# Second cross attention of a two-layer decoder on one Trainium2 core: six bank-wide products of a rotation become two three-bank operations

## The chip, the cores and the metric

The kernel runs on one core of a Trainium2 chip, in one launch. The metric is the device time in microseconds (us); lower is better. The kernel before took 2346.61 us (median of 3 runs, 2343.43 to 2349.24). Engines are named as in the profile: PE is TensorE (PEld its weight loads), DVE is VectorE, ACT is ScalarE, POOL is GpSimd.

## The reference

Two decoder layers, each of self attention, cross attention and feed forward, with a residual and a layer norm behind each. The change lies in the second layer's cross attention: 4 batches of 512 queries, 64 keys, 16 heads. Cut to what matters (names shortened):

```python
q_big = einsum('bshk,hkq->bshq', (x @ Wq.T).reshape(B, S, H, 128), w_kc_q)       # 384 wide
q_big = q_big * cos_q + rotate_half(q_big) * sin_q                                # the rotation
kv_r  = rope(ctx)                                                                 # 64 keys, 128 wide
q_r   = einsum('bshq,hqr->bhsr', q_big, W_qr)
k_r   = einsum('bld,hdr->bhlr', kv_r, W_kr)
attn  = softmax(einsum('bhsr,bhlr->bhsl', q_r, k_r))
ctx_c = einsum('bhsl,bld->bhsd', attn, kv_r)
out   = einsum('bhsd,hkd->bhsk', ctx_c, w_kc_kv).reshape(B, S, H * 128) @ Wo.T
```

`rotate_half` swaps the halves of the 384 elements and turns the sign of one. The kernel folds `W_qr` and `k_r` into one matrix (`e_g`), so the scores are `e_g` times the rotated `q_big`.

## The kernel before

The stage works in units. A unit is a pair of heads `hp` (8 of them) and a batch `b` (4), so there are 32 units, `u = 4 * hp + b`, and each holds two heads `a`. A rotation is numbered `n = 2 * u + a`; there are 64. Every engine runs a program of its own, written by hand in a fixed order, and they meet only at semaphores. `hp = 0` is written out, and a loop runs over the others.

What a unit asks of each engine, in order:

- **PE**: at `b == 0` the keys; the queries of both heads (`query`, 24 matmuls into banks 4 and 5); the scores of the unit before (`scores(u - 1)`, line 1745, 6 pairs of f32 matmuls); `big(hp, b, 0)`, the 384-wide query of head 0: 12 matmuls, 3 for each of 4 banks in the order 0, 3, 1, 2 (lines 120 to 122); `keys_side`, which makes `e_g`; `back(u - 2)`; `big(hp, b, 1)` into the same 4 banks; `turn(u - 1)`.
- **DVE**: low halves of the queries (`eq_lo`, line 1924); the end of the softmax of `u - 2` (lines 1966 to 1968); `rotate(u, 0)`; `low` (line 1947); one weight item's low half (`ew_lo`, line 1683, from `e_raw` and `ew_hi`, both in SBUF); `rotate(u, 1)`; `centre(u - 1)` (lines 1956 and 1959).
- **ACT**: high halves, copies, and `exps(u - 1)` as the last step of a unit, which waits for `centre(u - 1)`. The queries' high halves of the next unit come behind it, and at `b == 0` the keys' high halves too.
- **POOL**: two adds for each rotation (line 1695), 128 in all, and nothing else in this stage.

A rotation takes banks 0 to 3. The 384-wide query lies there in blocks of 128 rows, which the weights order so that the partner of the block in bank `c` lies in bank `3 - c`. For each `c` of 3 DVE multiplies bank `c` by `e_cos[c]` into `e_p[a][c]` (line 1933) and bank `3 - c` by `e_sin[2 - c]` into `e_t2[c]` (line 1939; the trace calls that tile `e_t`). The three sums `e_p += e_t2` are parted: POOL makes those of `c = 0` and `c = 1`, DVE that of `c = 2` (line 1942). Each of the three reads two tiles of SBUF and no bank; each product reads one bank and one tile of SBUF.

`e_rot` counts the 7 DVE operations of a rotation, and three kinds of wait read it. POOL starts sum 0 when product pair 0 is done (count 2) and sum 1 at count 4. PE may write banks 0 and 3 of the next `big` at count 2, and banks 1 and 2 at count 6. `scores(u)` waits for all 7 of both rotations, for both of POOL's sums of each (`e_pd`) and for `e_g`. `e_t2` is one buffer: a product into it waits for the sum of the rotation before.

Of the kernel before, what the change touches and what calls it, by code (L numbers as in the profile page):

```python
# [7 lines left out]
ALU = mybir.AluOpType  # L8
# [56 lines left out]
def build(nc, io):  # L65
# [4 lines left out]
    def at(name, kb, shape, dtype):  # L70

        return nc.alloc_sbuf_tensor_at(name, [P] + list(shape), dtype, offset=ORIGIN + int(kb * KB))

    def sem(name):
        return ctx.enter_context(nc.semaphore(name))

    with ctx:
# [24 lines left out]
        banks = ctx.enter_context(nc.psum_tensor("banks", [P, 8, 512], F32))  # L102
# [15 lines left out]
        def mm3(pe, out, w_hi, w_lo, x_hi, x_lo, start, stop):  # L118

            nc.tensor.matmul(out, w_hi, x_hi, start=start, stop=False)  # L120
            nc.tensor.matmul(out, w_hi, x_lo, start=False, stop=False)  # L121
            return nc.tensor.matmul(out, w_lo, x_hi, start=False, stop=stop)  # L122

        def above(n, least):

            return not isinstance(n, int) or n >= least
# [1457 lines left out]

        PAIRS = HEADS // 2
        QC = 3
        ROT = 2 * QC + 1
        ITEM = 640
        W_Q, W_KCQ, W_QR, W_KR = 0, 1024, 2048, 2432
        e_raw = at("e_raw", 66, [2, ITEM], F32)  # L1590
        e_cos = at("e_cos", 71, [QC, S], F32)
        e_sin = at("e_sin", 77, [QC, S], F32)
# [15 lines left out]
        e_p = at("e_p", 162, [2, QC, S], F32)  # L1608
        e_t2 = at("e_t2", 174, [QC, S], F32)
# [19 lines left out]
        e_rot = sem("e_rot")  # L1629
        e_pd = sem("e_pd")  # L1630
# [22 lines left out]
        def weights(slot, part, first, width):  # L1653

            w = (ew_hi, ew_lo)[part]
            return w[:, slot, :, :].rearrange("p q n -> p (q n)")[:, first:first + width]
# [30 lines left out]
        def pool_e(pool):  # L1687
            pool.wait_ge(d_proj, 1)
            nc.gpsimd.memset(kr_hi[:, :, :, :], 0.0).then_inc(e_zeroed, 1)
            nc.gpsimd.memset(kr_lo[:, :, :, :], 0.0).then_inc(e_zeroed, 1)  # L1690

            def add(n, a):
                for c in range(QC - 1):
                    pool.wait_ge(e_rot, ROT * n + 2 * c + 2)
                    nc.gpsimd.tensor_tensor(e_p[:, a, c, :], e_p[:, a, c, :], e_t2[:, c, :], ALU.add)\  # L1695
                        .then_inc(e_pd, 1)

            with pool.Fori(0, PAIRS * B) as u:
                for a in range(2):
                    add(2 * u + a, a)  # L1700

        def tensor_e(pe):
# [15 lines left out]
            def big(hp, b, a):  # L1718
                n = 2 * (B * hp + b) + a
                pe.wait_ge(e_qlo, n + 1)  # L1720
                for c in (0, 3, 1, 2):
                    if above(n, 1) and c in (0, 1):
                        pe.wait_ge(e_rot, ROT * (n - 1) + (2, 2 * QC)[c])
                    first = W_KCQ + a * 4 * P + c * P
                    last = mm3(pe, banks[:, c, :], weights(hp % 2, 0, first, P), weights(hp % 2, 1, first, P),
                               eq_hi[:, a, :], eq_lo[:, a, :], True, True)
                last.then_inc(e_big, 1)
# [9 lines left out]
            def scores(u):  # L1737
                pe.wait_ge(e_pd, 2 * (QC - 1) * (u + 1))
                pe.wait_ge(e_rot, ROT * 2 * (u + 1))
                pe.wait_ge(e_gd, u + 1)  # L1740
# [23 lines left out]
            def unit(hp, b):  # L1764
                u = B * hp + b
                later = [not isinstance(u, int) or u >= n for n in range(4)]
                if b == 0:
                    pe.wait_ge(e_wlo, 4 * (hp + 1))
                    keys(hp)
                if later[1]:  # L1770
                    pe.wait_ge(e_gd, u)
                query(hp, b, 0)
                if later[3]:
                    pe.wait_ge(e_ptlo, u - 2)
                query(hp, b, 1)
                if b == 0:
                    pe.wait_ge(e_krlo, 2 * (hp + 1))
                if later[1]:
                    scores(u - 1)
                big(hp, b, 0)  # L1780
                keys_side(hp, b)
                if later[2]:
                    pe.wait_ge(e_qlo, 2 * u + 2)
                    back(u - 2)
                big(hp, b, 1)
                if later[1]:
                    turn(u - 1)
# [47 lines left out]
        def scalar_e(act):  # L1835
# [20 lines left out]
            def high(hp, b):  # L1856
                act.wait_ge(e_back, B * hp + b + 1)
                act.nop(nofuse=True)
                nc.scalar.copy(ept[:, b, 0, hp, :], banks[:, 5, :]).then_inc(e_pthi, 1)
# [34 lines left out]
            high(PAIRS - 1, B - 1)  # L1894
            act.wait_ge(e_rot, ROT * 2 * PAIRS * B)
            for g in range(HEADS // 4):
# [16 lines left out]
        def vector_e(vec, step):  # L1913
# [13 lines left out]
            def rotate(u, a):  # L1927
                n = 2 * u + a
                vec.wait_ge(e_big, n + 1)
                if not isinstance(u, int) or u:  # L1930
                    vec.wait_ge(e_s, u)
                for c in range(QC):
                    nc.vector.tensor_tensor(e_p[:, a, c, :], banks[:, c, :], e_cos[:, c, :], ALU.mult).then_inc(e_rot, 1)  # L1933
                    if above(n, 1):
                        if c < QC - 1:
                            vec.wait_ge(e_pd, (QC - 1) * (n - 1) + c + 1)
                        else:
                            vec.wait_ge(e_rot, ROT * n)
                    nc.vector.tensor_tensor(e_t2[:, c, :], banks[:, QC - c, :], e_sin[:, QC - 1 - c, :], ALU.mult)\  # L1939
                        .then_inc(e_rot, 1)  # L1940
                vec.wait_ge(e_rot, ROT * n + 2 * QC)
                nc.vector.tensor_tensor(e_p[:, a, QC - 1, :], e_p[:, a, QC - 1, :], e_t2[:, QC - 1, :], ALU.add)\
                    .then_inc(e_rot, 1)

            def low(hp, b):
                vec.wait_ge(e_pthi, B * hp + b + 1)
# [24 lines left out]
            def unit(hp, b):  # L1971
                u = B * hp + b
                later = [not isinstance(u, int) or u >= n for n in range(3)]
                if b == 0:
                    keys(hp)
                query(u, 0)
                query(u, 1)
                if later[2]:
                    scale(u - 2)
                rotate(u, 0)  # L1980
                if later[2]:
                    low(*ago(hp, b, 2))
                vector_item(vec, hp + 1, b)
                rotate(u, 1)
                if later[1]:
                    centre(u - 1)
# [792 lines left out]
```

## Time and profile before

| | us |
|---|---|
| median of 3 runs | 2346.61 |
| lowest, highest | 2343.43, 2349.24 |
| the profiled execution, its own time | 2344.24 |
| its span, first to last instruction | 2342.4 |
| PE busy over the span | 1902.7 (81%) |
| DVE busy | 1448.6 (62%) |
| ACT busy | 795.4 (34%) |
| POOL busy | 615.6 (26%) |
| first and last start of a rotation's product | 1314.1, 1850.1 |

The profile is one execution. A span of 2342.4 us lies in a run of 2344.24 us, so 1.8 us lie around it. The stage of the change fills about 537 us of it. There the timeline lists instructions by their start, with their length, and in brackets how long the engine had been idle and who released it. DVE operations follow one another with starts closer than their lengths, and PE's matmuls overlap, so a distance between starts says what an operation costs the engine, and its length when its result is there.

### The profile page before, as it was taken

Reading aid. Unit: us, or ns where it says so; the run is one execution under the profiler, and the core shown is the slowest. Engines: PE = TensorE matmul, PEld = TensorE weight load, DVE = VectorE, ACT = ScalarE, POOL = GpSimd, SP = SyncE. Lnnn points to the kernel's source line nnn. Section 1 sums busy time; section 2 is a strip of 40 time slices with the busy share of each in tenths; the row PEclk is TensorE's granted clock in tenths of the full one; section 3 lists DMA queues with packets and bytes.
Section 4 is the critical chain, followed back from the end, with each engine's and each line's share of the span. In section 5 each row is a group of like instructions: output and inputs, shape, how many; then the busy total and the mean of one; then the engine's idle time right before and its main releaser. Section 6 shows DMA issues by size and latency. Waiting matters only on the chain.

```text
span 2342.4 us, 33213 instructions
## 1 busy us (share of the span) xinstructions
PE 1902.7 (81%) x10980; PEld 944.2 (40%) x10980; DVE 1448.6 (62%) x2353; ACT 795.4 (34%) x1215; POOL 615.6 (26%) x432
## 2 busy tenths in 40 slices
PE   7997666589999965899997788888888768659980
PEld 3444433344344432555553333344433334335540
DVE  4568667765652363566665688888888744443327
ACT  3334344443233321544443322222222231323432
POOL 3101000039970013222221232232322200134433
PEclk9998898789999976999999999999999889759995
DMA  6322012213430000000020100000000111523325
GB/s 262 108 72 77 1 36 72 72 65 125 172 134 0 0 0 14 21 22 15 20 64 2 34 18 22 17 22 17 22 17 17 37 56 40 200 68 108 111 88 194
DMA packets 51576, 143.09 MB, mean 61 GB/s; under 512 B 8031, under 2 KB 15071, under 8 KB 47264
## 3 DMA queue, kind: packets, MB, share of 16 engines
q1 hardware_dynamic: 45248, 123.28, 15.3%
q0 software_dynamic: 6240, 18.62, 2.5%
q8 instruction: 57, 0.93, 0.2%
q14 instruction: 31, 0.25, 0.0%
HBM read 106.22 MB, written 31.20 MB: 59 GB/s over the span
## 4 chain that ended last, share of the span: by engine, by line
PE 48%; issue 24%; DVE 14%; POOL 7%; ACT 4%; DMA 2%; SPq 1%; DVEq 1%; POOLq 0%; ACTq 0%
PE banks L120 8%; PE banks L122 8%; PE banks L121 8%; POOL e_p L1695 5%; PE banks L938 4%; PE banks L940 4%; PE banks L1320 2%; PE banks L949 2%; PE banks L951 2%; DVE bn_raw L147 1%; PE banks L1286 1%; PE banks L1824 1%; DVE sm_max L594 1%; DVE d_nmax L1501 1%; DVE xn L163 1%
## 5 line engine op out<-in xcount | busy, mean ns | idle before, releaser
L1695 POOL TENSOR_TENSOR e_p<-e_p,e_t 128x512 f32<-128x512 f32 x128 | 159.9, 1271 | 396.4 <-DVE e_t L1939 396.4
L938 PE MATMUL banks<-xT_hi,wc 128*128 (+1 forms) x512 | 194.4, 380 | 0.4 <-ACTq L990 0.4
L940 PE MATMUL banks<-xT_lo,wc 128*128 (+1 forms) x512 | 194.3, 380 | 0.0
L1933 DVE TENSOR_TENSOR e_p<-banks,e_cos 128x512 f32<-128x512 f32 x192 | 130.4, 679 | 47.2 <-PE banks L122 47.0
L120 PE MATMUL banks<-eq_hi,ew_hi 128*128 128x512 f16 x256 | 97.9, 383 | 45.0 <-DVE e_t L1939 45.0
L1000 DVE SCALAR_TENSOR_TENSOR c_hid<-banks,tern,c_silu 128x512 f32<-128x512 f32 x64 | 48.4, 757 | 137.5 <-PE banks L940 137.4
L1939 DVE TENSOR_TENSOR e_t<-banks,e_sin 128x512 f32<-128x512 f32 x192 | 129.8, 676 | 0.0
L1501 DVE TENSOR_REDUCE d_nmax<-banks 128x1 f32<-128x384 f32 (+1 forms) x192 | 87.5, 501 | 51.7 <-PE banks L1288 51.6
L1854 ACT ACTIVATE e_sm<-e_sm 128x512 f32<-128x512 f32 x32 | 20.1, 629 | 284.1 <-DVE e_sm L1959 284.1
L1745 PE MATMUL banks<-e_p,e_g 128*64 128x512 f32 x384 | 92.0, 615 | 20.1 <-DVE kr_lo L1918 15.6
L1006 DVE TENSOR_TENSOR ch_lo<-c_hid,ch_hi 128x512 f16<-128x512 f32 x64 | 80.3, 1254 | 43.8 <-ACT ch_hi L988 43.8
L949 PE MATMUL banks<-wc,ch_hi 128*128 (+1 forms) x256 | 98.1, 383 | 6.2 <-DVE ch_lo L1006 6.2
L1434 ACT ACTIVATE d_prob<-banks 128x512 f32<-128x512 f32 x160 | 92.9, 596 | 29.5 <-PE banks L1302 25.9
L951 PE MATMUL banks<-wc,ch_lo 128*128 (+1 forms) x256 | 98.0, 383 | 0.0
L120 PE MATMUL banks<-xT_hi,ew_hi 128*128 128x512 f16 x256 | 97.7, 382 | 0.0
L121 PE MATMUL banks<-xT_lo,ew_hi 128*128 128x512 f16 x256 | 97.5, 381 | 0.0
L122 PE MATMUL banks<-xT_hi,ew_lo 128*128 128x512 f16 x256 | 97.5, 381 | 0.0
L227 POOL COPY resid<-xn 128x512 f32 x24 | 17.8, 740 | 302.5 <-DVE xn L163 302.5
L122 PE MATMUL banks<-eq_hi,ew_lo 128*128 128x512 f16 x256 | 97.0, 379 | 0.0
L121 PE MATMUL banks<-eq_lo,ew_hi 128*128 128x512 f16 x256 | 97.0, 379 | 0.0
L214 PE MATMUL banks<-ident,xn 128*128 128x128 f32 x256 | 52.6, 369 | 47.4 <-DVE xn L163 47.3
L1286 PE MATMUL banks<-d_ks,d_qs 128*128 (+4 forms) x256 | 69.9, 314 | 22.1 <-DVE d_nmax L1501 8.7
(384 smaller groups left out, 5006.0 us busy)
## 6 DMA issues: line engine op xcount, KB each, us to landing
raw<-wc SPq DMA_DIRECT2D x24, 1024.0 KB, 5.0
e_raw<-we SPq DMA_DIRECT2D x48, 320.0 KB, 2.9
p_raw<-wf SPq DMA_DIRECT2D x16, 768.0 KB, 5.6
wsplit<-p_cut SPq DMA_DIRECT2D x16, 768.0 KB, 4.0
f_w<-wsplit SPq DMA_DIRECT2D x16, 768.0 KB, 6.5
f_back<-ybuf SPq DMA_DIRECT2D x8, 1024.0 KB, 13.0
xT_raw<-xT SPq DMA_DIRECT2D x4, 1024.0 KB, 16.3
wa_raw<-wa SPq DMA_DIRECT2D x4, 1024.0 KB, 10.2
```

What stands on the lines that cost most here:

```text
L120: nc.tensor.matmul(out, w_hi, x_hi, start=start, stop=False)
L121: nc.tensor.matmul(out, w_hi, x_lo, start=False, stop=False)
L122: return nc.tensor.matmul(out, w_lo, x_hi, start=False, stop=stop)
L938: nc.tensor.matmul(out, wc[:, KC * w + k, bass.ts(e, P)], xT_hi[:, k, bass.ts(b, S)], start=k == 0, stop=False)
L940: last = nc.tensor.matmul(out, wc[:, KC * w + k, bass.ts(e, P)], xT_lo[:, k, bass.ts(b, S)], start=False, stop=k == KC - 1)
L949: nc.tensor.matmul(banks[:, 4 + t, :], ch_hi[:, j % 2, bass.ts(t, P)], wc[:, 8 + q, bass.ts(j, D)], start=first, stop=False)
L951: last = nc.tensor.matmul(banks[:, 4 + t, :], ch_lo[:, j % 2, bass.ts(t, P)], wc[:, 8 + q, bass.ts(j, D)], start=False, stop=final)
L1286: nc.tensor.matmul(banks[:, 2 + i % 2, first:first + n], d_qs[:, 4 * m + 2 * (i // 5) + a, bass.ts(t, P)], d_ks[:, b % 2, KV - 1, 0:n], st ...
L1501: last = nc.vector.tensor_reduce(d_nmax[:, t, pair + a:pair + a + 1], bank[:, first:first + (t + 1) * P], AX.X, ALU.max, negate=True)
L1695: nc.gpsimd.tensor_tensor(e_p[:, a, c, :], e_p[:, a, c, :], e_t2[:, c, :], ALU.add)\
L1933: nc.vector.tensor_tensor(e_p[:, a, c, :], banks[:, c, :], e_cos[:, c, :], ALU.mult).then_inc(e_rot, 1)
L1939: nc.vector.tensor_tensor(e_t2[:, c, :], banks[:, QC - c, :], e_sin[:, QC - 1 - c, :], ALU.mult)\
```

## The change

One rotation's three cosine products become one operation over banks 0 to 2, and its three sine products another over banks 1 to 3. `e_rot` now counts 3 operations for each rotation: cosine, sine, DVE's own sum. The blocks of `e_t2` lie in reverse order, and the sums take them so.

```diff
-        ROT = 2 * QC + 1
+        ROT = 3
...
             def add(n, a):
                 for c in range(QC - 1):
-                    pool.wait_ge(e_rot, ROT * n + 2 * c + 2)
-                    nc.gpsimd.tensor_tensor(e_p[:, a, c, :], e_p[:, a, c, :], e_t2[:, c, :], ALU.add)\
+                    pool.wait_ge(e_rot, ROT * n + 2)
+                    nc.gpsimd.tensor_tensor(e_p[:, a, c, :], e_p[:, a, c, :], e_t2[:, QC - 1 - c, :], ALU.add)\
                         .then_inc(e_pd, 1)
...
                 for c in (0, 3, 1, 2):
-                    if above(n, 1) and c in (0, 1):
-                        pe.wait_ge(e_rot, ROT * (n - 1) + (2, 2 * QC)[c])
+                    if above(n, 1) and c in (0, 3):
+                        pe.wait_ge(e_rot, ROT * (n - 1) + (1 if c == 0 else 2))
...
-                for c in range(QC):
-                    nc.vector.tensor_tensor(e_p[:, a, c, :], banks[:, c, :], e_cos[:, c, :], ALU.mult).then_inc(e_rot, 1)
-                    if above(n, 1):
-                        if c < QC - 1:
-                            vec.wait_ge(e_pd, (QC - 1) * (n - 1) + c + 1)
-                        else:
-                            vec.wait_ge(e_rot, ROT * n)
-                    nc.vector.tensor_tensor(e_t2[:, c, :], banks[:, QC - c, :], e_sin[:, QC - 1 - c, :], ALU.mult)\
-                        .then_inc(e_rot, 1)
-                vec.wait_ge(e_rot, ROT * n + 2 * QC)
-                nc.vector.tensor_tensor(e_p[:, a, QC - 1, :], e_p[:, a, QC - 1, :], e_t2[:, QC - 1, :], ALU.add)\
-                    .then_inc(e_rot, 1)
+                nc.vector.tensor_tensor(e_p[:, a, :, :], banks[:, 0:QC, :], e_cos[:, :, :], ALU.mult).then_inc(e_rot, 1)
+                if above(n, 1):
+                    vec.wait_ge(e_pd, (QC - 1) * n)
+                    vec.wait_ge(e_rot, ROT * n)
+                nc.vector.tensor_tensor(e_t2[:, :, :], banks[:, 1:QC + 1, :], e_sin[:, :, :], ALU.mult).then_inc(e_rot, 1)
+                vec.wait_ge(e_rot, ROT * n + 2)
+                nc.vector.tensor_tensor(e_p[:, a, QC - 1, :], e_p[:, a, QC - 1, :], e_t2[:, 0, :], ALU.add).then_inc(e_rot, 1)
```

On DVE a rotation of the first units reads so, before (-) and now (+); line 1683 is the weight item that follows the first rotation of a unit:

```order
-L1933 TENSOR_TENSOR e_p<-banks,e_cos 128x512 [waits e_big]
-L1939 TENSOR_TENSOR e_t_155<-banks,e_sin 128x512 [waits e_pd]
-L1933 TENSOR_TENSOR e_p<-banks,e_cos 128x512
-L1939 TENSOR_TENSOR e_t_155<-banks,e_sin 128x512 [waits e_pd]
-L1933 TENSOR_TENSOR e_p<-banks,e_cos 128x512
-L1939 TENSOR_TENSOR e_t_155<-banks,e_sin 128x512 [waits e_rot]
-L1942 TENSOR_TENSOR e_p<-e_p,e_t_155 128x512 [waits e_rot]
+L1932 TENSOR_TENSOR e_p<-banks,e_cos 128x1536 [waits e_big]
+L1936 TENSOR_TENSOR e_t_155<-banks,e_sin 128x1536 [waits e_rot,e_pd]
+L1938 TENSOR_TENSOR e_p<-e_p,e_t_155 128x512 [waits e_rot]
```

Seven operations became three, and DVE's own sum still comes last, behind its wait for the last product.

On PE, within the 12 matmuls of a `big`, the second wait for `e_rot` stands three matmuls earlier:

```order
 L122 MATMUL banks<-eq_hi,ew_lo 128x512
+L120 MATMUL banks<-eq_hi,ew_hi 128x512 [waits e_rot]
+L121 MATMUL banks<-eq_lo,ew_hi 128x512
+L122 MATMUL banks<-eq_hi,ew_lo 128x512
 L120 MATMUL banks<-eq_hi,ew_hi 128x512
-L121 MATMUL banks<-eq_lo,ew_hi 128x512
-L122 MATMUL banks<-eq_hi,ew_lo 128x512
-L120 MATMUL banks<-eq_hi,ew_hi 128x512 [waits e_rot]
 L121 MATMUL banks<-eq_lo,ew_hi 128x512
```

It was ahead of the third group of three (bank 1) and is now ahead of the second (bank 3), so nine matmuls stand behind it where six did.

On POOL the two sums of a rotation had a wait each, for two different counts, and now have the same count to wait for:

```order
-L1695 TENSOR_TENSOR e_p<-e_p,e_t_155 128x512 [waits e_rot]
-L1694 REGISTER_ALU
-L1695 TENSOR_TENSOR e_p<-e_p,e_t_155 128x512 [waits e_rot]
+L1695 TENSOR_TENSOR e_p<-e_p,e_t_155 128x512 [waits e_rot] x2
```

Both now start behind the sine operation, at the same event as DVE's own sum.

## Rows read from the trace of the kernel before

**Rows 1.** Busy time by stretch: a unit, and one followed by b == 0.

```profile
core 0: us, PE busy (x) PEld busy (x) DVE busy (x) ACT busy (x) POOL busy (x), PEclk, DMA share, GB/s
1600.82:1617.10 16.28, 14.92 (x79) 6.66 (x78) 13.98 (x24) 3.90 (x7) 5.00 (x4) 1.00 0.06 20
1633.38:1652.88 19.50, 15.49 (x82) 7.05 (x81) 16.79 (x29) 4.66 (x9) 4.99 (x4) 1.00 0.06 17
```

**Rows 2.** Timeline of a unit, 1600 to 1618 us, first half: first rotation.

```profile
1600.82 0.39 PE L120 MATMUL banks<-eq_hi,ew_hi 128*128 128x512 f16 x1
...
1603.21 0.38 PE L122 MATMUL banks<-eq_hi,ew_lo 128*128 128x512 f16 x1
...
1603.62 0.69 DVE L1933 TENSOR_TENSOR e_p<-banks,e_cos 128x512 f32<-128x512 f32 x1 [0.94 <-PE banks L122]
...
1604.23 0.68 DVE L1939 TENSOR_TENSOR e_t<-banks,e_sin 128x512 f32<-128x512 f32 x1
...
1604.97 0.39 PE L120 MATMUL banks<-eq_hi,ew_hi 128*128 128x512 f16 x1 [0.44 <-DVE e_t L1939]
...
1604.99 2.50 POOL L1695 TENSOR_TENSOR e_p<-e_p,e_t 128x512 f32<-128x512 f32 x2 [8.21 <-DVE e_t L1939]
...
1606.62 0.68 DVE L1939 TENSOR_TENSOR e_t<-banks,e_sin 128x512 f32<-128x512 f32 x1
1607.34 0.70 DVE L1942 TENSOR_TENSOR e_p<-e_p,e_t 128x512 f32<-128x512 f32 x1
...
1607.36 0.39 PE L120 MATMUL banks<-eq_hi,ew_hi 128*128 128x512 f16 x1 [0.92 <-DVE e_t L1939]
```

**Rows 3.** The same timeline, second half: second rotation and scores.

```profile
1608.45 0.38 PE L122 MATMUL banks<-eq_hi,ew_lo 128*128 128x512 f16 x1
...
1608.57 0.81 DVE L1683 SCALAR_TENSOR_TENSOR ew_lo<-e_raw,ew_hi 128x640 f32 x1
...
1609.30 0.68 DVE L1933 TENSOR_TENSOR e_p<-banks,e_cos 128x512 f32<-128x512 f32 x1
...
1610.65 2.50 POOL L1695 TENSOR_TENSOR e_p<-e_p,e_t 128x512 f32<-128x512 f32 x2 [3.16 <-DVE e_t L1939]
...
1613.62 0.68 DVE L1956 TENSOR_REDUCE sm_max<-banks 128x8 f32<-128x512 f32 x1
...
1614.38 2.79 PE L1745 MATMUL banks<-e_p,e_g 128*64 128x512 f32 x12
...
1617.10 0.39 PE L120 MATMUL banks<-eq_hi,ew_hi 128*128 128x512 f16 x1
```

**Rows 4.** Waits of PE, 1330 to 1850 us: in total, times, longest.

```profile
PE banks L120 <- DVE e_t L1939: 43.2, 62, 1.0
```

**Rows 5.** Timeline of PE, the scores computed within a unit of b == 0.

```profile
1650.15 2.80 PE L1745 MATMUL banks<-e_p,e_g 128*64 128x512 f32 x12 [2.24 <-DVE kr_lo L1918]
1652.88 0.39 PE L120 MATMUL banks<-eq_hi,ew_hi 128*128 128x512 f16 x1
```

**Rows 6.** Timeline of PE, the scores of the last unit.

```profile
1851.62 5.39 PE L1745 MATMUL banks<-e_p,e_g 128*64 128x512 f32 x12 [4.53 <-POOL e_p L1695]
```

**Rows 7.** Groups of DVE by form: count, busy us and mean ns by width.

```profile
L1933 DVE TENSOR_TENSOR e_p<-banks,e_cos 128x512 f32<-128x512 f32 x192 | 130.4, 679 | 47.2 <-PE banks L122 47.0
...
L849 DVE TENSOR_TENSOR pt_lo<-banks,pt_hi 128x1024 f16<-128x1024 f32 x16 | 19.5, 1221 | 19.2 <-ACT pt_hi L743 19.2
...
L1488 DVE TENSOR_TENSOR d_ks<-d_rot,dr_hi 32x2560 f16<-32x2560 f32 x2 | 5.6, 2817 | 12.2 <-ACT dr_hi L1413 12.2
```

**Rows 8.** Timelines of POOL and DVE in a layer norm: POOL starts first.

```profile
883.35 1.40 POOL L229 TENSOR_TENSOR resid<-xn,bias_d 128x512 f32 x1 [2.39 <-DVE xn L163]
...
883.65 1.64 DVE L167 TENSOR_TENSOR resid<-xn,bias_d 128x512 f32 x1
```

**Rows 9.** Timelines in the first feed forward: DVE starts first; then line 2165 as a whole.

```profile
569.37 0.69 DVE L1006 TENSOR_TENSOR ch_lo<-c_hid,ch_hi 128x512 f16<-128x512 f32 x1 [0.68 <-ACT ch_hi L988]
...
569.42 3.60 POOL L2165 TENSOR_TENSOR p_cut<-p_raw,p_cut 128x1536 f16<-128x1536 f32 x1
...
L2165 POOL TENSOR_TENSOR p_cut<-p_raw,p_cut x16: 3096/3103/3595, 551.1 to 688.6; 128x1536 f16<-128x1536 f32 x16
```

## The prediction

> **What bounds the kernel now.** I went from coarse to fine: busy time by stretch, the timeline of one unit, the waits, then rows elsewhere that price what this stage doesn't show. A usual unit lasts 16.28 us, with PE busy 14.92 and DVE 13.98 at the full granted clock of 1.00 (2.4 GHz); one followed by a unit of `b == 0` lasts 19.50 [rows 1]. Both engines are nearly full, so the order of their hand-overs decides. I count on a unit clock that starts with the first matmul of `big(hp, b, 0)` (1600.82 is 0) and ends with the next one's (16.28) [rows 2, 3].
>
> On that clock the first rotation starts at 2.80, 0.41 after the start of the last of the 12 matmuls (1603.21) [rows 2]. PE then stops twice for it, 0.44 and 0.92 us: at 4.15, 0.06 after the first sine product's end (1604.23 + 0.68), and at 6.54, 0.06 after the third's (1606.62 + 0.68 is 6.48 on the clock) [rows 2]. Such stops add up to 43.2 us [rows 4]. The last matmul of `big(hp, b, 1)` starts at 7.63, the second rotation at 8.48, POOL's second pair of sums runs from 9.83 to 12.33, and DVE starts `centre` at 12.80 [rows 3]. PE turns and computes the queries meanwhile, and goes into the scores at 13.56 with no wait; the next unit starts 2.72 later [rows 3]. So in a usual unit **PE sets the pace**, POOL has 1.2 us to spare, and the stops for banks are part of the path. Only where `b == 0` follows does the path run through DVE: the scores wait 2.24 us for the keys' low half and start at 16.77 (1650.15 - 1633.38) [rows 1, 5]. It hangs on `centre`, then ACT. There are 31 hand-overs: 24 usual, 7 into `b == 0`.
>
> **The DVE operations.** Products 512 wide take 0.68 and start 0.60 apart [rows 2, 7]. None of 1536 exists. 1024 wide from two banks takes 1.22, 2560 wide takes 2.82 [rows 7]. One more 512 costs 0.54 by the first two, 0.53 by the last two, so I take 1.76 (bounds: 1.60, three times 0.53 with no fixed part at all, and 1.88, three starts 0.60 apart with nothing saved). The next may start 0.08 before it ends, as now. Two take 2 x 1.76 - 0.08 = **3.44** from start to end, where six took 3.68 (6.48 - 2.80). The sine operation of the first rotation ends at 6.24 instead of 6.48: DVE gains 0.24 for each rotation, 15 us over 64.
>
> **PE's stops.** Bank 0 comes free at 2.80 + 1.76, so the first stop ends at 4.62 instead of 4.15. The second stop is now ahead of bank 3 and ends at 6.30, 0.24 earlier than 6.54, but nine matmuls stand behind it instead of six, and three cost 3 x 0.215 = 0.65 (six took 7.63 - 6.54 = 1.09 from first to last start). The last one starts at 8.04, **0.41 later**. That alone lengthens a usual unit by 0.41: the early release of two banks, which let PE work under the rotation, is gone.
>
> **POOL's sums.** They started 0.08 after the first sine product (1604.91 to 1604.99) [rows 2]. Both now start 0.08 after the whole sine operation, and all their 2.50 us follow it. Today the second pair ends at 12.33, only 0.17 behind the last sine product (8.48 + 3.68 = 12.16).
>
> **The SBUF port, the term that decides.** POOL's first sum and DVE's own now start at the same event: DVE 0.04 after it (1607.30 to 1607.34), POOL 0.08 after [rows 2]. Both read two SBUF tiles. Elsewhere such a pair doesn't run side by side. Where POOL was 0.30 ahead, a DVE sum of this size took 1.64 instead of 0.69: it ran as if started at 883.65 + 0.95 = 884.60, 0.15 before POOL's record ends at 884.75 [rows 8]. Where DVE was 0.05 ahead, DVE took its 0.69 and POOL 3.60 instead of 3.10 [rows 9]. Here DVE is 0.04 to 0.05 ahead, nearest to the second case. So I take DVE's 0.70 unchanged and POOL's first sum held by 0.51 (the 0.50, plus 0.01 for starting that much closer). The Trainium skill, SBUF — State Buffer, Who interferes with whom, says that the two block each other for a whole instruction, and that the order of issue decides who waits; by that rule alone the order here gives the same forecast, and rows 8 and 9 agree with it.
>
> A second clash follows. `ew_lo` also reads two SBUF tiles. It starts 1.27 after the last sine product (1608.57 - 1607.30) [rows 3], today when POOL is idle. POOL's held first sum will end at 0.08 + 0.51 + 1.27 = 1.86 after the sine's end, so `ew_lo` runs as if started at 1.71, **0.44 late**. The second rotation followed the last sine product by 2.00 and now by 2.44: 6.24 + 2.44 = 8.68. PE's data would be there at 8.04 + 0.41 = 8.45, so DVE sets it. POOL's second sum, held by `ew_lo` in turn, ends near 6.24 + 3.7 = 9.9, before the second sine operation overwrites `e_t2` at 8.68 + 1.68 = 10.36. That has 0.4 us of cover and costs nothing.
>
> Second rotation: sine done at 8.68 + 3.44 = 12.12, POOL starts at 12.20 and is done at 12.20 + 0.51 + 2.50 = 15.21. I let the scores start at 15.29. PE would be there at 13.56 + 0.41 = 13.97, so it waits 1.3 for POOL. Against 13.56 that is **1.73 more for each usual unit**, 24 x 1.73 = 41.5 us. `centre` starts 0.64 after the last sine product today (12.80 - 12.16) and so at 12.76 instead of 12.80: the 7 hand-overs into `b == 0` don't move (the keys' chain at 16.77 also covers POOL's 15.21). In the last unit the scores follow at once on the last sum: today DVE's own, 12.90 (in the first rotation it ends 1607.34 + 0.70 - 1603.62 = 4.42 after the start [rows 2], and 8.48 + 4.42 is 12.90), then POOL's, 15.21: 2.3 us more, once. SP's queue and ACT have nothing moved.
>
> **Sum.** 41.5 + 0 + 2.3 = 43.8. The profiled execution took 2344.24 (span 2342.4 and 1.8 around it), which gives 2388; its time is 2.4 under the median of the runs, so I forecast **2390 us**, 1.9% slower. Of a product's length, both rotations carry it on this path: with 1.60 it is 0.64 less for each unit (2375), with 1.88 it is 0.48 more (2402).
>
> **Rivals.**
>
> *POOL gets the port first* (20%). The lead is 0.045 us; were DVE to ask for the port later in its instruction than POOL, 0.05 would not be enough. For it: the lead is barely inside what rows 9 show. Then DVE's sum runs as if started 1.20 after the sine's end, 1.16 late, POOL's second sum is held by about 0.45, and `ew_lo` by 0.45. Second rotation at 6.24 + 2.00 + 1.16 + 0.45 = 9.85, sine done 13.29, POOL done at 13.29 + 0.08 + 2.50 + 0.45 = 16.32, scores 16.40: 2.84 more, 24 x 2.84 = 68. `centre` at 13.29 + 0.64 + 1.16 = 15.09, 2.29 late, 7 x 2.29 = 16. With 3.4 for the end: 88, so 2434. PE would then wait 5.1 us ahead of the scores of `b == 0`. After 4.53 us of waiting in the last unit the same matmuls took 5.39 instead of 2.80 [rows 5, 6]; 7 x 2.6 = 18 more would make 2452.
>
> *No clash* (8%). Were the sums free to overlap, the second rotation would start at PE's 8.45, sine done 11.89, POOL 14.47, scores 14.55: 0.99 x 24 = 24, less 7 x 0.27 for DVE's lead, plus 1.6 at the end: 24 us, 2370. Rows 8 and 9 speak against it; for it only that DVE's sum today loses nothing (0.70) to POOL's last 0.15 us [rows 2].
>
> *Faster* (3%): DVE's saved time counts. If the path were DVE's own chain, each unit would gain 2 x 0.24 and 31 of them 15 us: 2332. The `b == 0` hand-over shows such a chain, a usual unit doesn't, since PE enters the scores without a wait. It decides from the point at which POOL's end no longer passes 13.56: 2.80 + 2.44 + 3.09 + 0.08 and two rotations' products, so a pair must take 2.58 or less and one operation 1.33, against 1.76; PE's own 0.41 must vanish too. The Trainium skill, VectorE: DVE Perf Modes, Rules for kernel authors, says to reduce the number of operations, not of semaphores. By that rule the change is right, and the time would be this rival's; the rows agree on the saving (0.24 a rotation) and not on its place.
>
> *Nothing measurable* (3%): the delays lie in slack that I don't see, or an order of waits other than I read it: 2340 to 2353.
>
> **How the numbers follow.** The forecast has 66%: 2390, own range 2375 to 2402. The range of 8 in 10 takes in "no clash" with shorter operations below, 2364, and above the larger part of "POOL first", 2440; outside are the clock's extra, and both small cases. A measurement of this kernel tells some 0.3% (7 us) from no change. Slower by more: 66 + 20 + 8 = 94%; within: 3%; faster: 3%.
>
> **What would show it.** The profile after should have the 1536-wide operations at 1.76 us; DVE's own sum at 0.70 and POOL's first at 1.78 (the other way round, near 1.86 and 1.27, is the first rival); `ew_lo` at 1.25 instead of 0.81; PE waiting 1.3 us ahead of line 1745 in usual units, released by POOL, where it waits for nothing now; a usual unit of 18.0 us and one into `b == 0` of 19.5. Wrong I would be if `ew_lo` stayed at 0.81, or if PE went into the scores with no wait. The weakest step is the port: a lead of 0.05 us parts 2390 from 2434.

## The result, and the profile after

The changed kernel takes **2404.1 us** (median of 4 runs, 2401.96 to 2404.25). The kernel before, in 4 runs beside them, takes 2347.31 (2343.43 to 2349.24). The ratio is 1.0242, with a 95% interval of 1.0224 to 1.026: 2.4% slower. The forecast was 2390, with a range of 2364 to 2440 for 8 in 10. The narrower range of its main case, 2375 to 2402, which allows for the length of the wide product alone, is just missed.

The page of the changed kernel, its head and the groups that the change touches (busy us, mean ns of one, idle time of the engine before them and what ended most of it):

```profile
span 2402.4 us, 32844 instructions
PE 1925.1 (80%) x10980; PEld 955.0 (40%) x10980; DVE 1449.4 (60%) x2097; ACT 796.6 (33%) x1215; POOL 666.8 (28%) x432
...
L1695 POOL TENSOR_TENSOR e_p<-e_p,e_t 128x512 f32<-128x512 f32 x128 | 210.4, 1663 | 403.7 <-DVE e_t L1936 403.7
...
L1932 DVE TENSOR_TENSOR e_p<-banks,e_cos 128x1536 f32<-128x1536 f32 x64 | 112.2, 1753 | 100.1 <-PE banks L122 100.1
...
L1745 PE MATMUL banks<-e_p,e_g 128*64 128x512 f32 x384 | 93.5, 622 | 50.7 <-POOL e_p L1695 36.9
```

The last row is the new path. The scores wait for POOL's sums, 36.9 us in all; before, PE went into the scores of a usual unit with no wait [rows 3].

Busy time by stretch (the columns of [rows 1]): a unit with the clock full, a unit in which the granted clock fell, and the scores just ahead of that unit, where it fell too.

```profile
1637.78:1655.91 18.13, 14.99 (x80) 6.78 (x78) 14.02 (x16) 3.90 (x7) 6.58 (x4) 1.00 0.06 18
1618.28:1637.78 19.50, 16.67 (x79) 7.39 (x78) 14.07 (x15) 3.90 (x7) 6.57 (x4) 0.91 0.07 17
1613.86:1618.28 4.42, 4.42 (x13) 1.19 (x13) 2.48 (x5) 0.00 (x0) 0.00 (x0) 0.61 0.00 0
```

In the first row PE and DVE do the same work as before at the same clock (14.99 and 14.02 us against 14.92 and 13.98), in 18.13 instead of 16.28 us. POOL is busy for 6.58 instead of 5.00: the 1.58 more are time in which its sums were held.

The timeline of that unit on DVE, POOL and PE:

```profile
1640.58 1.76 DVE L1932 TENSOR_TENSOR e_p<-banks,e_cos 128x1536 f32<-128x1536 f32 x1 [2.76 <-PE banks L122]
1642.25 1.75 DVE L1936 TENSOR_TENSOR e_t<-banks,e_sin 128x1536 f32<-128x1536 f32 x1
1644.03 0.69 DVE L1938 TENSOR_TENSOR e_p<-e_p,e_t 128x512 f32<-128x512 f32 x1
1645.24 1.29 DVE L1683 SCALAR_TENSOR_TENSOR ew_lo<-e_raw,ew_hi 128x640 f32 x1
1646.46 1.75 DVE L1932 TENSOR_TENSOR e_p<-banks,e_cos 128x1536 f32<-128x1536 f32 x1
...
1642.39 0.39 PE L120 MATMUL banks<-eq_hi,ew_hi 128*128 128x512 f16 x1 [0.91 <-DVE e_p L1932]
...
1644.06 0.39 PE L120 MATMUL banks<-eq_hi,ew_hi 128*128 128x512 f16 x1 [0.84 <-DVE e_t L1936]
...
1644.08 3.59 POOL L1695 TENSOR_TENSOR e_p<-e_p,e_t 128x512 f32<-128x512 f32 x2 [9.27 <-DVE e_t L1936]
...
1649.94 2.99 POOL L1695 TENSOR_TENSOR e_p<-e_p,e_t 128x512 f32<-128x512 f32 x2 [2.28 <-DVE e_t L1936]
...
1653.17 2.80 PE L1745 MATMUL banks<-e_p,e_g 128*64 128x512 f32 x12 [1.39 <-POOL e_p L1695]
```

Read it against [rows 2, 3]. The cosine operation takes 1.76. DVE's own sum starts first and keeps its 0.69. POOL starts 0.05 behind it and takes 3.59 for two sums that took 2.50. `ew_lo` meets POOL's second sum and takes 1.29 instead of 0.81. The second pair of sums ends at 1652.93 (1649.94 + 2.99), and the scores start 0.24 later.

The whole execution grew by 60.0 us of span. From the starts of the first cosine products, stage by stage:

| part | before | after | more |
|---|---|---|---|
| ahead of the first rotation (code not changed) | 1314.1 | 1320.9 | +6.8 |
| 24 usual units, with the clock full | 24 x 16.28 | 21 x 18.13, 3 x 17.95 | +43.9 |
| 7 units into `b == 0` | 19.50 | 19.44 | -0.4 |
| extra in 7 units with a fall of the granted clock | 0 | 1.1 to 1.7 each | +9.7 |
| last rotations to the last scores | 10.17 | 12.43 | +2.3 |
| behind that | | | -2.2 |

Kernels of the experiments that also have the same code ahead of the stage start it between 1316.4 and 1321.5, so the 6.8 is not put down to the change. The profiled execution of the kernel before is also a quick one, 3.1 us under its median of 2347.31, while that of the changed kernel (2404.18) is at its median: the medians differ by 56.8.

### The profile page after: what moved, and what is told of

The parts are those of the page before. It is cut to its first block, busy times and chain, and to the rows that moved or that the text cites. A ratio compares the mean times of both kernels' runs of the same rounds, so it can differ in the third digit from the quotient of the medians.

```text
span 2402.4 us, 32844 instructions
## 1 busy us (share of the span) xinstructions
PE 1925.1 (80%) x10980; PEld 955.0 (40%) x10980; DVE 1449.4 (60%) x2097; ACT 796.6 (33%) x1215; POOL 666.8 (28%) x432
## 4 chain that ended last, share of the span: by engine, by line
PE 46%; issue 25%; DVE 13%; POOL 8%; ACT 4%; DMA 2%; SPq 1%; DVEq 1%; POOLq 0%; ACTq 0%
PE banks L120 8%; PE banks L122 8%; PE banks L121 8%; POOL e_p L1695 7%; PE banks L938 4%; PE banks L940 4%; PE banks L1320 2%; PE banks L949 2%; PE banks L951 2%; DVE bn_raw L147 1%; DVE d_nmax L1501 1%; PE banks L1286 1%; PE banks L214 1%; DVE sm_max L594 1%; DVE xn L163 1%
## 5 line engine op out<-in xcount | busy, mean ns | idle before, releaser
L1695 POOL TENSOR_TENSOR e_p<-e_p,e_t 128x512 f32<-128x512 f32 x128 | 210.4, 1663 | 403.7 <-DVE e_t L1936 403.7
L1932 DVE TENSOR_TENSOR e_p<-banks,e_cos 128x1536 f32<-128x1536 f32 x64 | 112.2, 1753 | 100.1 <-PE banks L122 100.1
L1745 PE MATMUL banks<-e_p,e_g 128*64 128x512 f32 x384 | 93.5, 622 | 50.7 <-POOL e_p L1695 36.9
L1936 DVE TENSOR_TENSOR e_t<-banks,e_sin 128x1536 f32<-128x1536 f32 x64 | 111.7, 1746 | 0.0
L1006 DVE TENSOR_TENSOR ch_lo<-c_hid,ch_hi 128x512 f16<-128x512 f32 x64 | 80.2, 1253 | 43.8 <-ACT ch_hi L988 43.8
L214 PE MATMUL banks<-ident,xn 128*128 128x128 f32 x256 | 59.7, 404 | 44.2 <-DVE xn L163 44.1
```

The costliest lines, as they stand in the source:

```text
L1745: last = nc.tensor.matmul(banks[64 * a:64 * a + 64, 6, :], e_g[:, c, a, :], e_p[:, a, c, :], start=c == 0, stop=c == QC - 1)
L1932: nc.vector.tensor_tensor(e_p[:, a, :, :], banks[:, 0:QC, :], e_cos[:, :, :], ALU.mult).then_inc(e_rot, 1)
L1936: nc.vector.tensor_tensor(e_t2[:, :, :], banks[:, 1:QC + 1, :], e_sin[:, :, :], ALU.mult).then_inc(e_rot, 1)
```

## Experiments

A unit's length is always the distance from one unit's first cosine product to the next one's. "Usual" is one without a fall of the granted clock. Each stretch quoted is a usual unit and, where there are two, one into `b == 0`.

### The parts, alone

**POOL late.** The kernel before, with both sums waiting for the last sine product.

```diff
-                    pool.wait_ge(e_rot, ROT * n + 2 * c + 2)
+                    pool.wait_ge(e_rot, ROT * n + 2 * QC)
```

> The kernel before, with one edit: both of POOL's sums wait for all six products of a rotation. Nothing is merged. Theory A (the loss comes from POOL's sums starting behind the last product, at the same event as DVE's own sum, and from the port that they then fight for): on the unit clock the first rotation ends at 6.48, ew_lo is held 0.46, the second rotation starts at 8.94, its last product ends at 12.62, POOL's pair takes 2.99 from 12.70 and PE enters the scores at 15.9 instead of 13.56. A usual unit grows by 2.3 to 2.4 us, 24 of them by 57; with 3 for the units of b == 0 and 3 at the end it is 2347 + 63 = 2410, slower than the change itself, 2405 to 2420. Theory B (PE's stops for the banks cost the time): nothing of PE's waits is touched, so within 5 us of 2347. Theory C (the wide operations themselves are slow): 2347 too.

```profile
1881.03:1899.68 18.65, 14.99 (x81) 6.82 (x79) 14.54 (x24) 3.90 (x7) 6.58 (x4) 1.00 0.06 18
```

2443.24 us, ratio 1.0411 (1.0392 to 1.043). The unit grew by 2.37 us, inside the expected 2.3 to 2.4: this one wait costs more than the whole change does (1.85), since here DVE hasn't the 0.24 a rotation from merging. The total missed its range, because the granted clock fell in 21 of the 31 units; a usual unit then takes about 20.3, and the falls together cost some 35 us.

**PE late.** The kernel before, with bank 0 released by the fifth product and bank 3, ahead of nine matmuls, by the sixth.

```diff
-                    if above(n, 1) and c in (0, 1):
-                        pe.wait_ge(e_rot, ROT * (n - 1) + (2, 2 * QC)[c])
+                    if above(n, 1) and c in (0, 3):
+                        pe.wait_ge(e_rot, ROT * (n - 1) + (2 * QC - 1 if c == 0 else 2 * QC))
```

> The kernel before, with one edit: PE takes banks 0 and 3 behind the fifth and sixth product instead of both behind the second. Theory A: the second stop ends at 6.54 and nine matmuls follow, the last at 8.28; the scores are entered 0.65 later, POOL is done before that. 24 x 0.65 + 7 x 0.2 = 17 us, 2364 (2358 to 2370). Theory B (PE's stops are most of the change's 57 us): 40 us or more, above 2387. Theory C: 2347 or little over.

```profile
1557.92:1574.90 16.98, 14.75 (x81) 6.71 (x79) 14.16 (x24) 3.90 (x7) 5.00 (x4) 1.00 0.07 19
```

2386.48 us, 1.017 (1.0144 to 1.0196). The unit is 16.98 for an expected 16.93. The total again missed its range (2358 to 2370): the rest above 2364 is the clock, 13 falls that cost some 21 us.

**Only the cosine merged**, and **only the sine merged**; each with the counts that belong to it (`ROT = QC + 2`). For the cosine, POOL and PE keep their release by single sine products:

```diff
-                    pool.wait_ge(e_rot, ROT * n + 2 * c + 2)
+                    pool.wait_ge(e_rot, ROT * n + c + 2)
...
-                    if above(n, 1) and c in (0, 1):
-                        pe.wait_ge(e_rot, ROT * (n - 1) + (2, 2 * QC)[c])
+                    if above(n, 1) and c != 2:
+                        pe.wait_ge(e_rot, ROT * (n - 1) + {0: 1, 3: 2, 1: QC + 1}[c])
```

> Only the three cosine products are one operation; the sine products stay apart, with PE and POOL waiting for each. Theory A: a rotation takes 3.55 instead of 3.68. POOL's first sum starts 2.43 after the rotation's start, the second 0.08 behind DVE's own sum and is held by it to 1.74 us; ew_lo is held 0.46. Scores entered at 14.45 instead of 13.56: 24 x 0.89 + 7 x 0.24 = 23 us, 2370 (2360 to 2380). Theory B: PE gets bank 0 later but every other bank as before or earlier, so 2347 or a little under. Theory C: half of the change's loss, 2375.

For the sine, both sums wait for the one operation, and so does bank 3:

```diff
-                    pool.wait_ge(e_rot, ROT * n + 2 * c + 2)
+                    pool.wait_ge(e_rot, ROT * n + QC + 1)
...
-                    if above(n, 1) and c in (0, 1):
-                        pe.wait_ge(e_rot, ROT * (n - 1) + (2, 2 * QC)[c])
+                    if above(n, 1) and c in (0, 3):
+                        pe.wait_ge(e_rot, ROT * (n - 1) + (1 if c == 0 else QC + 1))
```

> Only the three sine products are one operation; the cosine products stay apart, and PE may take bank 0 behind the first of them. Theory A: as the change, with each rotation 0.13 longer (3.55 instead of 3.42): 2404 + 24 x 0.26 = 2410 (2403 to 2418). Theory B: the first stop is gone and the second 0.13 later: 24 x 0.52 = 12 us, 2360. Theory C: half of the loss, 2375.

The cosine alone, and then the sine alone:

```profile
1602.36:1619.53 17.17, 14.99 (x81) 6.78 (x79) 14.28 (x19) 3.90 (x7) 5.93 (x4) 1.00 0.07 19
```

```profile
1666.80:1685.18 18.38, 14.83 (x81) 6.81 (x79) 14.27 (x19) 3.90 (x7) 6.57 (x4) 1.00 0.06 18
```

Cosine: 2372.29 us, 1.0103 (1.008 to 1.0126), unit 17.17 as expected, where 16.28 was, and 2 falls. Sine: 2423.55 us, 1.0316 (1.0289 to 1.0342), unit 18.39 as expected, and 20 falls of the clock, so that the total missed its range. The sine operation carries most of the loss, for it is the one that POOL waits for. Merging the cosine on top of it helps (18.39 to 18.13): the saving on DVE is real once DVE stands ahead of POOL on the path.

### The port

**Who is first.** The change, with an empty instruction on DVE between its wait and its own sum.

```diff
+                vec.nop(nofuse=True)
                 nc.vector.tensor_tensor(e_p[:, a, QC - 1, :], e_p[:, a, QC - 1, :], e_t2[:, 0, :], ALU.add).then_inc(e_rot, 1)
```

> The change, with one empty instruction on DVE between its wait for the sine operation and its own sum, so that the sum starts some 0.07 later, behind POOL's start instead of ahead of it. Theory A (whoever is first by hundredths gets the port for a whole operation): POOL's first sum falls to 1.27, DVE's own rises from 0.69 to about 1.8, a usual unit is 19.2 instead of 18.13 and one into b == 0 21.8 instead of 19.44: 24 x 1.1 + 7 x 2.3 = 42 us over 2404, 2446, and up to 25 more from falls of the clock. Rival (the port is shared or goes by rank, not by order): DVE's sum stays at 0.69, the empty instruction costs 0.07 in each rotation, 2404 to 2412.

The second rotation of one unit, POOL and DVE:

```profile
1656.09 2.94 POOL L1695 TENSOR_TENSOR e_p<-e_p,e_t 128x512 f32<-128x512 f32 x2 [13.50 <-DVE e_t L1936]
...
1656.12 1.79 DVE L1939 TENSOR_TENSOR e_p<-e_p,e_t 128x512 f32<-128x512 f32 x1
```

2466.53 us, 1.0514 (1.0496 to 1.0531); usual unit 19.23, into `b == 0` 21.78, and 22 falls, within the 25 us above 2446 that the expectation allowed the clock. This is the first rival of the prediction, made to happen. In the change DVE starts 0.05 ahead, takes 0.69, and POOL is held. Here it starts 0.03 behind and takes 1.79. So 0.08 us in the order of two starts is worth 1.1 us a unit in the usual unit and 2.3 in the one into `b == 0`. The Trainium skill, SBUF — State Buffer, Who interferes with whom, says that the order of issue and not the shape decides who is blocked; these rows agree.

**The item out of POOL's way.** The change, with the weight item of batch b-1 taken ahead of the first rotation of batch b.

```diff
+                if b:
+                    vector_item(vec, hp + 1, b - 1)
...
-                vector_item(vec, hp + 1, b)
+                if b == B - 1:
+                    vector_item(vec, hp + 1, b)
```

> The change, with ew_lo moved: for b of 1 to 3 the item of the batch before is taken ahead of the first rotation, where DVE waits for PE, and only the last item of a pair of heads stays between the rotations. Theory A: in 3 of 4 units ew_lo is 0.81 and nothing is held between the rotations, so PE's matmuls set the second one's start, at 8.43 instead of 8.70: a usual unit of 17.87 against 18.13, 6 us less, 2398 (2390 to 2404, the falls of the clock included). Rival (the clash with ew_lo costs nothing, PE or POOL covers it): 2404 and units of 18.13.

Every instruction of line 1683 (ns: least, median, most), in the change and here:

```profile
L1683 DVE SCALAR_TENSOR_TENSOR ew_lo<-e_raw,ew_hi x48: 817/1288/1889, 1303.7 to 1953.0; 128x640 f32 x28, 128x640 f16<-128x640 f32 x20
```

```profile
L1683 DVE SCALAR_TENSOR_TENSOR ew_lo<-e_raw,ew_hi x48: 815/820/1293, 1300.2 to 1947.5; 128x640 f32 x28, 128x640 f16<-128x640 f32 x20
```

2398.57 us, 1.0217 (1.02 to 1.0235); unit 17.90 for an expected 17.87. The hold goes, but only 0.23 comes back, as expected if PE's data then sets the second rotation. The totals' intervals overlap, so this rests on the unit.

**No clash.** The same, and DVE's own sum left out, so that POOL's sums meet nothing in 3 of 4 units; in the fourth the weight item still lies between the rotations. The kernel leaves out the sine part of the third block, so its scores are not the right ones.

```diff
-                vec.wait_ge(e_rot, ROT * n + 2)
-                nc.vector.tensor_tensor(e_p[:, a, QC - 1, :], e_p[:, a, QC - 1, :], e_t2[:, 0, :], ALU.add).then_inc(e_rot, 1)
```

> The kernel of e4_item_moved with DVE's own sum left out as well: the sine part of the third block is missing from the scores. It shows the change without any fight for the port in 3 of 4 units. Theory A: POOL's pair takes 2.50 instead of 2.99 and PE enters the scores at 14.67: a usual unit of 17.4 against 17.87 in e4_item_moved, one into b == 0 18.6: 2347 + 27 - 6 = 2368, up to 10 more from the clock. What is left over the kernel before is then the lateness alone. Rival (the pair of sums takes 2.99 whatever DVE does): 17.87 and 2392.

Every sum of POOL, in the change and here:

```profile
L1695 POOL TENSOR_TENSOR e_p<-e_p,e_t x128: 1257/1771/1860, 1324.4 to 1912.4; 128x512 f32<-128x512 f32 x128
```

```profile
L1695 POOL TENSOR_TENSOR e_p<-e_p,e_t x128: 1259/1267/1859, 1320.0 to 1875.0; 128x512 f32<-128x512 f32 x128
```

2367.51 us, 1.0098 (1.008 to 1.0116); usual unit 17.21, expected 17.4. The median sum goes from 1.77 back to 1.27. Still 0.93 over before: what is lost by POOL starting behind the last product, without any fight for the port. The clock fell in 3 units. Of the 0.19 below the expectation, most is the hand-over from POOL to PE, 0.05 us here instead of 0.24 (see below).

**No POOL.** The change with all three sums on DVE, one after the other.

```diff
+                for c in range(QC):
+                    nc.vector.tensor_tensor(e_p[:, a, c, :], e_p[:, a, c, :], e_t2[:, QC - 1 - c, :], ALU.add).then_inc(e_rot, 1)
```

> The change, with all three sums on DVE as three operations, and none on POOL. Theory A (port and lateness of POOL's sums): no operation is held by another, ew_lo stays at 0.81. The sums cost DVE 1.2 us more in each rotation, yet the scores are entered at 14.9 instead of 15.4 on the unit clock: a usual unit of 17.6 against the change's 18.13; one into b == 0 21.4 against 19.44, since centre comes 1.9 later. 24 x 1.34 + 7 x 1.93 = 46 over 2347, and 10 to 20 more if the clock falls in the longer waits of b == 0 (the second theory on the clock, below): 2400 to 2415. Rival to A (the sums cost what they cost, wherever they are): a usual unit of 18.13 + 2.4 = 20.5 and 2460. On the clock: if it falls only where PE waits about 4 us or longer, it falls in all 7 b == 0 units and nowhere else.

Timeline of its DVE and ACT, behind the second rotation:

```profile
1651.91 1.89 DVE L1934 TENSOR_TENSOR e_p<-e_p,e_t 128x512 f32<-128x512 f32 x3
...
1661.77 0.63 ACT L1850 ACTIVATE e_sm<-e_sm 128x512 f32<-128x512 f32 x1 [11.01 <-DVE e_sm L1950]
1662.30 1.07 ACT L1842 ACTIVATE eq_hi<-banks 128x512 f16<-128x512 f32 x2
...
1662.91 1.29 DVE L1920 SCALAR_TENSOR_TENSOR eq_lo<-banks,eq_hi 128x512 f16<-128x512 f32 x2 [1.18 <-ACT eq_hi L1842]
```

2419.49 us, 1.0301 (1.0278 to 1.0324); usual unit 18.09 for an expected 17.6, and 24.23 into `b == 0`, with a fall of the clock in each of the seven, behind waits of PE of 3.2 us at most, and one more in the first unit; the expectation had tied falls to waits of about 4. Three sums in 1.89 us on DVE beat two held ones on POOL in 2.99, and the unit is still as long. Both of the expectation's units missed, and so did its total. The scores start at 14.80 on the unit clock, where 14.9 was expected, so the step on the port held. What it lacked is behind them: `centre` comes 1.9 us late, ACT's exponentials wait for it, the halves of the next queries stand behind them on ACT, and `big` then waits 0.50 for the low half. That chain has no slack left when DVE does the sums.

### What was left on the table

**Banks in the order 0, 3, 2, 1**, the kernel before otherwise; then **the same with the item moved** as above.

```diff
-                for c in (0, 3, 1, 2):
-                    if above(n, 1) and c in (0, 1):
-                        pe.wait_ge(e_rot, ROT * (n - 1) + (2, 2 * QC)[c])
+                for c in (0, 3, 2, 1):
+                    if above(n, 1) and c != 3:
+                        pe.wait_ge(e_rot, ROT * (n - 1) + (2, 2 * QC, 2 * QC - 1)[c])
```

> The kernel before, with PE's banks in the order 0, 3, 2, 1, bank 2 taken behind the fifth product and bank 1 behind the sixth: the opposite of what the change does to PE's stops. If the stops are part of the path, the last matmul of a second big starts 0.6 earlier. The chain from centre over ACT's exponentials and the queries' halves to the next big ends at about 16.1 on the unit clock, though, so a usual unit can't fall below that: 16.15 against 16.28, 24 x 0.13 = 3 us, 2344 (2340 to 2347). Rival (PE's stops alone set the pace): 15.7 and 2333.

> The kernel of e9_bank_order with ew_lo moved as in e4_item_moved, so that the second rotation and centre come 0.7 earlier in 3 of 4 units. If the chain through centre is what holds e9_bank_order, it now ends at 15.4 and PE's 15.7 counts: 24 x 0.55 = 13 us, 2334 (2330 to 2340). Rival (the chain is not the limit): as e9_bank_order.

Alone 2345.46 us, 0.9984 (0.9973 to 0.9995), unit 16.22: no gain that counts. With the item moved 2341.15 us, 0.9966 (0.9954 to 0.9978): the usual unit is 15.68, as expected, but the total is above the expected 2330 to 2340, since each of the 7 into `b == 0` takes 21.15 instead of 19.5. Stretches of it, and PE's wait there:

```profile
1828.64:1844.32 15.68, 14.92 (x81) 6.62 (x79) 14.07 (x24) 3.90 (x7) 5.00 (x4) 1.00 0.07 21
1639.47:1660.62 21.15, 17.14 (x84) 7.25 (x82) 14.92 (x25) 4.65 (x9) 5.00 (x4) 0.92 0.11 31
```

```profile
PE banks L1745 <- DVE kr_lo L1918: 15.8, 7, 2.3
```

The clock fell in each of the seven behind a wait of at most 2.3 us. The kernel with the banks reordered alone has the same seven waits (15.8 us, at most 2.3) and a fall behind two of them, units of 21.29 and 21.07 against 19.50. The kernel before has a 2.24 us wait at the same place [rows 5], and no fall in any of its 31 hand-overs in the profiled execution. Its other executions have a mean granted clock of 0.914 to 0.92 over the whole kernel, the profiled one 0.919, so falls there in some of them are not ruled out.

**That wait shortened.** Its chain starts with `kr_hi` on ACT, which stands behind the exponentials of the last unit. So these go behind the high halves of the next queries, on top of the last kernel; then that edit alone on the kernel before.

```diff
+                if later[2]:
+                    exps(u - 2)
...
-                if later[1]:
-                    exps(u - 1)
...
+            exps(last_unit - 1)
```

> The kernel of e10_order_item with ACT's exponentials moved behind the queries' high halves of the next unit, so that neither they nor the keys' halves wait for centre. Then nothing but PE's own work and its stops is left: a usual unit of 15.7, one into b == 0 of about 16.0 instead of 19.5: 24 x 0.6 + 7 x 3.5 = 39 us, 2308 (2300 to 2320). Rival (DVE, busy 14 of 16.3 us, becomes the bound): units of 16.2, 2325.

> The kernel before, with that move of the exponentials alone. A usual unit is PE's and stays at 16.28; one into b == 0 falls from 19.5 to 16.6: 7 x 2.9 = 20 us, 2327 (2322 to 2332). Rival (the wait of b == 0 is the keys' own, not centre's): 2347.

All three edits together, stretches of a usual unit and one into `b == 0`:

```profile
1738.69:1754.37 15.68, 14.92 (x81) 6.62 (x79) 13.98 (x23) 4.01 (x7) 5.01 (x4) 1.00 0.07 22
1624.03:1642.08 18.05, 15.50 (x84) 6.96 (x82) 14.83 (x26) 4.77 (x9) 5.00 (x4) 1.00 0.10 33
```

The edit of ACT alone, and its waits of PE in the stage:

```profile
1822.37:1838.65 16.28, 14.92 (x81) 6.66 (x79) 13.98 (x24) 4.11 (x7) 5.00 (x4) 1.00 0.06 20
1637.74:1655.79 18.05, 15.52 (x84) 7.04 (x82) 14.83 (x26) 4.77 (x9) 5.00 (x4) 1.00 0.06 18
```

```profile
PE banks L120 <- DVE e_t L1940: 43.2, 62, 1.0
PE banks L1745 <- DVE kr_lo L1919: 5.4, 7, 0.8
```

Together **2322.26 us, 0.9884 (0.9868 to 0.99)**, alone 2336.85 us, 0.9951 (0.9937 to 0.9964). Both totals are above their expected ranges. The wait for the keys is down to 0.8, and neither kernel has a fall in its 31 hand-overs. The unit into `b == 0` is 18.05 in both, where 16.0 and 16.6 were expected. With the edit of ACT alone it exceeds a usual unit by 1.77: PE has 0.60 more to do (15.52 against 14.92), and waits 0.40 for `ew_lo` and 0.77 for the keys' low half, which on DVE comes straight behind `centre`:

```profile
1643.79 0.28 PE L120 MATMUL banks<-kvr_hi,ew_hi 128*128 128x256 f16 x1 [0.40 <-DVE ew_lo L1683]
...
1650.26 2.79 PE L1745 MATMUL banks<-e_p,e_g 128*64 128x512 f32 x12 [0.77 <-DVE kr_lo L1919]
```

All three edits together beat both kernels of this study. The gain lay in the order of the hand-overs, of banks on PE and of ACT's and DVE's work, not in fewer operations.

## Why the prediction was right, and what it missed

**Sign, mechanism and place: right.** The size fell short: of the 57 us that came, 44 were forecast. The parts of a usual unit, forecast and measured on the unit clock of the prediction (zero is 1637.78):

| | forecast | measured |
|---|---|---|
| 1536-wide product | 1.76 | 1.76 |
| PE's first and second stop end | 4.62, 6.30 | 4.61, 6.28 |
| POOL's first sum, held | 1.78 | 1.77 |
| `ew_lo` | 1.25 | 1.29 |
| second rotation | 8.68 | 8.68 |
| POOL's second pair ends | 15.21 | 15.15 |
| scores | 15.29 | 15.39 |
| next unit | 18.0 | 18.13 |
| unit into `b == 0` | 19.5 | 19.44 |
| end of the stage | +2.3 | +2.3 |

**PE's stops.** With the clock full, the loss of 0.41 lies wholly under POOL's wait: in the timeline PE waits 1.39 ahead of the scores. The PE-late kernel has a loss of the same kind in the open, 0.70 for an expected 0.65. The stops may still have a price by way of the clock. Six of the changed kernel's seven falls come in the first unit of a pair of heads, within 0.7 us of the start of the matmul that ends the second stop. There the stops are 0.99 and 0.85 us (1.44 and 0.77 in the very first unit). Before, they were 0.44 and 0.92 or 0.93 there (0.97 and 0.84 in the very first unit), with no fall. The stops of one such unit, and the stretches around the fall:

```profile
1622.97 0.39 PE L120 MATMUL banks<-eq_hi,ew_hi 128*128 128x512 f16 x1 [0.99 <-DVE e_p L1932]
...
1624.64 0.39 PE L120 MATMUL banks<-eq_hi,ew_hi 128*128 128x512 f16 x1 [0.85 <-DVE e_t L1936]
...
1622.97:1625.06 2.09, 1.24 (x5) 0.42 (x6) 2.06 (x2) 0.42 (x1) 0.48 (x1) 1.00 0.00 0
1625.06:1628.00 2.94, 2.94 (x8) 1.11 (x7) 1.97 (x3) 0.00 (x0) 2.94 (x2) 0.50 0.00 0
```

These six falls make some 8 of the 9.7 us. That the stops bring them is argued from the place, not tested. Against it stands that other units of the change with stops of 0.91 and 0.84 had no fall, and that two first units, after the third and the seventh wait for the keys, had none either.

**The SBUF port.** The lead of 0.05 us was enough. The kernel with the empty instruction shows what the other order costs, and the kernel without clashes (its item moved and its third sum left out as well) what is left without one: by the units, 17.21 without clashes, 18.13 with DVE first, 19.23 with POOL first. The rival "no clash" would have been a unit of 17.27 (16.28 and 0.99), the rival "POOL first" one of 19.12 (16.28 and 2.84).

**Where DVE's 0.24 went.** It is there in both rotations; nothing of it shows in the unit against before, since POOL's sums no longer overlap the products. POOL late (18.65) against the change (18.13) shows about as much: 0.52 for two rotations.

**The step that failed is the sum: 43.8 for the stage and its end, where 55.4 came.** Two terms:

- *The clock's extra was left outside* (9.7 us). The prediction took a fall of the clock only into the first rival, for waits of 5 us. Seven units of the changed kernel had one, and no wait of PE there is over 2.1 us. Six lie behind the stops for banks, as shown above, and one in the scores behind a wait for the keys:

```profile
1613.86 4.48 PE L1745 MATMUL banks<-e_p,e_g 128*64 128x512 f32 x12 [1.98 <-DVE kr_lo L1918]
```

  Twelve matmuls that take 2.80 at 2.4 GHz took 4.48, at a granted clock of 0.61 in that stretch, which is mostly the 1.2 GHz level. In the experiments the extra is larger: 21 falls and some 35 of 96 us in POOL late, 22 falls with POOL first.

- *The hand-over from POOL to PE* was taken at 0.08, as from DVE to POOL. It takes 0.24, which with POOL's end 0.06 early makes the 0.1 a unit (2.4 us). In the first three units it is 0.05 (they last 17.95), and in the kernel without clashes everywhere. Where it is 0.24, the wait for POOL stands on a register instruction, and one more wait lies between it and the scores' first weight load; where it is 0.05, the wait for POOL stands on that weight load itself. That this is the cause is argued from the place, not tested.

The remaining 6.8 ahead of the stage and -2.2 behind it are not assigned.

**The rule on fewer operations.** The Trainium skill, VectorE: DVE Perf Modes, Rules for kernel authors, advises to reduce the number of operations rather than semaphores. Taken alone it pointed to 2332. Its saving showed, 0.24 a rotation; the intermediate semaphores were worth more, 2.37 us a unit in POOL late, and 1.85 are left of it in the change.

## What to carry to other kernels

Before merging operations, list who waits for each of the parts: here the first sine product let POOL start 2.3 us before the last one ended, and the merged one let it start with the last. If an engine starts at the same event as another that shares its port, look at who is first and by how much, for a few hundredths of a us then decide about a microsecond. And where a change adds waits of TensorE, leave room above the sum for the clock, for short stops as well as for long ones.

## What the runs showed of the hardware

- A two-input VectorE sum that starts 0.03 us behind a GpSimd sum takes 1.79 instead of 0.69; one that starts 0.05 ahead makes the GpSimd sum take 1.77 instead of 1.26. No partial sharing was seen.
- The granted clock fell in some units and not in others with almost the same waits: 2.24 us and no fall in the kernel before, at most 2.33 and a fall behind two of seven with the banks reordered, 2.25 and a fall in each of seven with the item moved as well. The length of the wait alone does not decide. What does was not found; more waiting of PE in a stage went with more falls (2 with the cosine alone, 3 without clashes, 13 with PE late, 20 to 22 where POOL sets the unit at 18.4 us or more), yet the change, at 18.13, has only 7. Each count is of one profiled execution.
- A product of 1536 over three banks takes 1.75 to 1.76, and the next starts 1.67 after it.
